# Turning the totals of a graph kernel with VectorE's 32x32 transposes

### Which function is being tuned?

```python
z = jnp.einsum('nc,kco->nko', x, W)
msg = jnp.zeros((src.shape[0], W.shape[2]), x.dtype)
for s in range(basis.shape[1]):
    msg = msg + basis[:, s, None] * z[src, wi[:, s]]
agg = jax.ops.segment_sum(msg, dst, num_segments=n)
cnt = jax.ops.segment_sum(jnp.ones((dst.shape[0],), x.dtype), dst, num_segments=n)
agg = agg / jnp.clip(cnt, 1.0)[:, None]
return agg + x @ R + b
```

### Which lines change?

In a layer one product with `fold` as its weights sums the four groups of partitions of `R` into bank 7 (32 partitions, 512 columns), and VectorE transposes the 32x32 blocks into `rts`. In the first phase VectorE transposes `R` itself, without a product; the degrees, from the second 32 partitions, are packed by a small ScalarE copy and stored by a DMA of their own. The stores are rows of 2 KB (in the first phase two pieces of 1 KB, and two of 32 bytes for the degrees). In a layer VectorE's transpose stands behind chunk 4, and ScalarE's store has moved from before chunk 4 to before chunk 6. The two tiles `row_hot` and `picked` move into the shared buffer.

```diff
-            def store_rows(n, own, cols, bank, stored):
-                act.wait_ge(rt_ready, n + 1)
-                if due(stored):
-                    act.wait_ge(rows_stored, stored)
-                nc.scalar.copy(rts[own, 0:cols], ps[own, bank, 0:cols]).then_inc(rt_out, 1)
-                act.wait_ge(rt_out, n + 1)
...
             def l0_rows(i):
-                store_rows(i, slice(64, P), 8 * CELL0, 7, 16 * i)
-                act.dma_start(cells_at(first_rows, i, 2), rts[64:P, :].rearrange("p (q f) -> p q f", q=8)
+                act.wait_ge(rt_out, i + 1)
+                to = first_rows[ds(i * STEP, STEP), :].rearrange("i (h f) -> i h f", h=2)
+                act.dma_start(to[:, :, 0:HALF_F], rts[0:CH, 0:ROW].rearrange("p (h f) -> p h f", h=2)
                               ).then_inc(rows_stored, 16)
+                deg = rts[CH:2 * CH, ROW:ROW0]
+                nc.scalar.copy(deg, rts[CH:2 * CH, 0:ROW].rearrange("p (s c) -> p s c", c=CH)[:, :, 0]
+                               ).then_inc(deg_out, 1)
+                act.wait_ge(deg_out, i + 1)
+                act.dma_start(to[:, :, HALF_F:HALF0], deg.rearrange("p (h s) -> p h s", h=2)).then_inc(rows_stored, 16)
...
-                    if ch == 4 and with_rows:
+                    if ch == 6 and with_rows:
                         l1_rows(l, i - 2)
...
             def l1_rows(l, i):
-                n = (l + 1) * STEPS + i
-                store_rows(n, slice(0, P), P, 7, rows0(path) + 16 * (n - STEPS))
-                act.dma_start(cells_at(agg_rows, i, 4), rts[:, 0:P].rearrange("p (q f) -> p q f", q=4)
-                              ).then_inc(rows_stored, 16)
+                act.wait_ge(rt_out, (l + 1) * STEPS + i + 1)
+                act.dma_start(agg_rows[ds(i * STEP, STEP), :], rts[0:CH, 0:ROW]).then_inc(rows_stored, 16)
...
+            def turn_first(n):
+                dve.wait_ge(R_ready, n + 1)
+                if due(n):
+                    dve.wait_ge(rows_stored, 32 * n)
+                v.transpose(rts[:, 0:ROW], R[0:2 * CH].rearrange("p s i -> p (s i)")).then_inc(rt_out, 1)
+
+            def turn_layer(l, i):
+                dve.wait_ge(rt_ready, l * STEPS + i + 1)
+                dve.wait_ge(rows_stored, rows0(path) + 16 * (l * STEPS + i))
+                v.transpose(rts[0:CH, 0:ROW], ps[0:CH, 7, :]).then_inc(rt_out, 1)
...
                     if ch == 2 and with_scan:
                         scan(n - 2, prior + LINKS1, P)
+                    if ch == 4 and with_scan:
+                        turn_layer(l, i - 2)
...
-            def totals_by_cell(n, first):
+            def totals_by_cell(n):
                 pe.wait_ge(R_ready, n + 1)
-                if due(n):
-                    pe.wait_ge(rt_out, n)
-                if first:
-                    for q in range(8):
-                        tr = nc.tensor.matmul(ps[64:P, 7, CELL0 * q:CELL0 * q + CELL0], R[:, 2 * q:2 * q + 2, :].rearrange("p s i -> p (s i)"),
-                                              ident[:, 0:CELL0], start=True, stop=True, tile_position=(0, 64))
-                else:
-                    for q in range(4):
-                        tr = nc.tensor.matmul(ps[:, 7, CH * q:CH * q + CH], R[:, 4 * q:4 * q + 4, :].rearrange("p s i -> p (s i)"), fold[:],
-                                              start=True, stop=True)
-                tr.then_inc(rt_ready, 1)
+                nc.tensor.matmul(ps[0:CH, 7, :], fold[:], R[:].rearrange("p s i -> p (s i)"), start=True, stop=True,
+                                 tile_position=(0, 0)).then_inc(rt_ready, 1)
```

More of the change, by code:

```diff
@@ L37 @@
 ROW = J * CH
-CELL0 = CH + 1
-ROW0 = J * CELL0
+ROW0 = ROW + J
+HALF0 = ROW0 // 2
+HALF_F = ROW // 2
 TPW = (2, 3, 5, 6)
@@ L130, in graph_kernel @@
         row_of = sb("row_of", [P, PK, P])
-        row_hot = sb("row_hot", [P, PK, WB, P])
         col_hot = sb("col_hot", [P, PK, J])
-        picked = sb("picked", [P, J, CH])
         tile_of = sb("tile_of", [P, NB])
@@ L172, in graph_kernel @@
         last = sb("last", [P, J])
-        rts = sb("rts", [P, 8 * CELL0])
+        rts = sb("rts", [2 * CH, ROW0])
         xw = sb("xw", [P, WB, ROW])
@@ L235, in graph_kernel @@
         xm, at = part(at, (16, GROUP, CH))
+        row_hot, at = part(at, (PK, WB, P))
+        picked, at = part(at, (J, CH))
+        assert at <= BIG
         first_own, at = part(0, (WB, ROW0))
@@ L280, in graph_kernel @@
         part_ready, R_ready, rt_ready, rt_out = sem("part_ready"), sem("R_ready"), sem("rt_ready"), sem("rt_out")
-        rows_stored = sem("rows_stored")
+        rows_stored, deg_out = sem("rows_stored"), sem("deg_out")
         agg_in = sems("agg_in", WB)
@@ L305, in rows0 @@
         def rows0(path):
-            return 16 * path.steps
+            return 32 * path.steps
         def last_tiles(path):
@@ L647, in scalar_program @@
                     copy_block(b)
-            def store_rows(n, own, cols, bank, stored):
-                act.wait_ge(rt_ready, n + 1)
-                if due(stored):
-                    act.wait_ge(rows_stored, stored)
-                nc.scalar.copy(rts[own, 0:cols], ps[own, bank, 0:cols]).then_inc(rt_out, 1)
-                act.wait_ge(rt_out, n + 1)
-            def cells_at(table, i, slots):
-                return table[ds(i * STEP, STEP), :].rearrange("i (q s f) -> s i q f", q=J // slots, s=slots)
             def first_layer(i, f):
@@ L918, in scan @@
                     dve.wait_ge(R_ready, n)
-                    dve.wait_ge(rt_ready, n)
+                    dve.wait_ge(rt_out, n)
                 v.tensor_tensor(goes[own], carry[own].unsqueeze(1).to_broadcast([parts, J, STEP]),
@@ L1017, in l0_step @@
                         at = at + SCAN
+                        turn_first(i - 1)
                 sum_inputs(i, 6)
@@ L1047, in vector_program @@
             steps[0] += SCAN
+            turn_first(STEPS - 1)
             GATHERS = 3 if path.narrow else 1
@@ L1112, in first_sums @@
                 dve.wait_ge(agg_in[b], 16 * GATHERS)
[L1113 to L1116, removed]
+                own = first_own[:, b, :].rearrange("p (h f) -> p h f", h=2)
+                beside = first_beside[:, b, :].rearrange("p (h f) -> p h f", h=2)
+                total = agg[:, b, :].rearrange("p (h f) -> p h f", h=2)
+                degree = rcnt[:, J * b:J * b + J].rearrange("p (h f) -> p h f", h=2)
                 if path.narrow:
-                    link(v.tensor_tensor(total, own[:, :, 0:CH], beside[:, :, 0:CH], ALU.add))
-                    link(v.tensor_tensor(degree, own[:, :, CH], beside[:, :, CH], ALU.add))
-                else:
-                    link(v.tensor_copy(total, own[:, :, 0:CH]))
-                    link(v.tensor_copy(degree, own[:, :, CH]))
+                    link(v.tensor_tensor(total, own[:, :, 0:HALF_F], beside[:, :, 0:HALF_F], ALU.add))
+                    link(v.tensor_tensor(degree, own[:, :, HALF_F:HALF0], beside[:, :, HALF_F:HALF0], ALU.add))
+                else:
+                    link(v.tensor_copy(total, own[:, :, 0:HALF_F]))
+                    link(v.tensor_copy(degree, own[:, :, HALF_F:HALF0]))
                 yb, xb, ab = nodes_of(y, b), nodes_of(xw, b), nodes_of(agg, b)
@@ L1194, in l1_step @@
                             dve.wait_ge(col_hot_ready, n1 + 1)
-                        v.tensor_tensor(picked[:], ps[:, 6, :].rearrange("p (j c) -> p j c", c=CH),
+                        v.tensor_tensor(picked, ps[:, 6, :].rearrange("p (j c) -> p j c", c=CH),
                                         col_hot[:, k, :].unsqueeze(2).to_broadcast([P, J, CH]), ALU.mult
@@ L1198, in l1_step @@
                         dve.wait_ge(pick_out, 2 * PK * n1 + 2 * k + 1)
-                        v.tensor_reduce(xg[:, QUART * (ch // 2) + PICK, :], picked[:].rearrange("p j c -> p c j"),
+                        v.tensor_reduce(xg[:, QUART * (ch // 2) + PICK, :], picked.rearrange("p j c -> p c j"),
                                         AX.X, ALU.add).then_inc(pick_out, 1)
@@ L1225, in vector_program @@
                 steps[0] = base1 + STEPS * per1 - 2 * SCAN
-                for n in ((l + 2) * STEPS - 2, (l + 2) * STEPS - 1):
-                    scan(n, steps[0], P)
+                for i in (STEPS - 2, STEPS - 1):
+                    scan((l + 1) * STEPS + i, steps[0], P)
                     steps[0] += SCAN
+                    turn_layer(l, i)
                 for par in range(2):
@@ L1414, in third_layer, with l0_step @@
                 tr.then_inc(tpw_ready[q % 8], 1)
-            def l0_step(i, groups, with_totals):
+            def l0_step(i, groups):
                 def item_sums(q):
@@ L1452, in l0_step @@
                 l0_degrees(i)
-                if with_totals:
-                    totals_by_cell(i - 1, True)
                 if groups == 7:
@@ L1465, in tensor_program @@
                 third_layer(0, q)
[L1466 to L1470, removed]
+            l0_step(0, 7)
```

(10 more changed lines are left out.)

### What did one profiled run look like?

One profiled execution on the slowest core, in us unless ns is written; L12 is line 12 of the kernel. 1 busy time (PEld: TensorE's weight loads), 2 busy tenths in 40 slices (PEclk: granted clock), 3 DMA queues, 4 the chain that ended last, 5 costly groups with the idle time before them and its releaser, 6 DMA issues.

```text
span 20574.9 us, 186425 instructions
## 1 busy us (share of the span) xinstructions
PE 15215.7 (74%) x56679; PEld 8238.0 (40%) x56679; DVE 11308.5 (55%) x19047; ACT 3320.2 (16%) x4009; POOL 11379.3 (55%) x12003
## 2 busy tenths in 40 slices
PE   7788888888867777777766767767776767777776
PEld 3333333433334444444433434444443444444443
DVE  5566555665555555555555555555555555555555
ACT  1111111111111111111111111111111111111111
POOL 4455555555545555555555555555554555555554
PEclk6666776676778888888888888888887888888888
DMA  1000000000010000000010000000001000000001
GB/s 33 13 15 15 15 15 15 15 15 15 15 23 17 17 16 16 16 16 16 17 24 16 16 17 16 17 17 16 16 16 24 16 17 16 17 17 16 16 16 23
DMA packets 977323, 353.01 MB, mean 17 GB/s; under 512 B 701604, under 2 KB 968821, under 8 KB 977013
## 3 DMA queue, kind: packets, MB, share of 16 engines
q0 software_dynamic: 386208, 210.78, 6.2%
q1 hardware_dynamic: 385724, 112.32, 2.5%
q10 hardware_dynamic: 205336, 29.28, 1.0%
HBM read 314.88 MB, written 36.56 MB: 17 GB/s over the span
## 4 chain that ended last, share of the span: by engine, by line
PE 49%; another core or an unknown queue 29%; issue 13%; ACT 5%; DVE 3%; ACTq 1%; DMA 0%; POOL 0%; SPq 0%; DVEq 0%; POOLq 0%
PE ps L1516 17%; PE ps L1504 16%; PE ps L1412 6%; PE ps L1527 4%; ACT big L753 3%; PE ps L1428 3%; PE ps L1401 2%; PE ps L1395 2%; ACTq L760 1%; DVE big L1009 1%; ACT big L677 1%; ACT rts L654 0%; PE ps L1385 0%; ACT big L667 0%
## 5 line engine op out<-in xcount | busy, mean ns | idle before, releaser
L540 POOL DMA_INDIRECT xg<-x_rows,idx x8790 | 8308.4, 945 | 6070.6 <-DVE big L1203 3479.9
L1504 PE MATMUL ps<-big 128*128 128x256 f32 x18816 | 5046.2, 422 | 951.5 <-ACT big L753 889.7
L1186 DVE TENSOR_TENSOR big<-ps,onehot 128x1024 f32<-128x1024 f32 x2352 | 2867.2, 1219 | 5018.9 <-remote 3333.9
L1504 PEld LDWEIGHTS ps<-big 128*128 128x128 f32 x18816 | 3869.7, 212 | 2800.4 <-issue 2269.0
L540 POOL DMA_INDIRECT xg<-in_x,idx x3125 | 2980.9, 954 | 2786.9 <-issue 1802.8
L1527 PE MATMUL ps<-big,w_taps 128*32 128x512 f32 x9408 | 1566.1, 744 | 3153.0 <-issue 3135.9
L753 ACT COPY big<-ps 128x1024 f32<-128x1024 f32 x2352 | 2353.9, 1013 | 8416.5 <-PE ps L1504 5307.2
L1516 PE MATMUL ps<-xw,row_hot 128*128 128x512 f32 x8232 | 3667.8, 597 | 16.3 <-DVE picked L1195 10.5
L1412 PE MATMUL ps<-w,big 65*128 65x256 f32 x6272 | 2423.2, 527 | 197.1 <-DVE big L1009 187.8
L1516 PEld LDWEIGHTS ps<-xw,row_hot 128*128 128x128 f32 x8232 | 1543.1, 190 | 1968.4 <-issue 1944.7
L1412 PEld LDWEIGHTS ps<-w,big 65*128 65x128 f32 x6272 | 1514.3, 259 | 1905.6 <-issue 1518.4
(11 more groups left out here) (139 smaller groups left out, 6721.7 us busy)
## 6 DMA issues: line engine op xcount, KB each, us to landing
xg<-x_rows,idx POOLq DMA_INDIRECT x8790
xg<-in_x,idx POOLq DMA_INDIRECT x3125
row_of<-pick_rows SPq DMA_DIRECT2D x294, 128.0 KB
agg_rows<-rts ACTq DMA_DIRECT2D x294, 64.0 KB
meta<-in_coord_t SPq DMA_DIRECT2D x294, 48.0 KB
idx<-in_src_t SPq DMA_DIRECT2D x784, 8.0 KB
big<-in_rad SPq DMA_DIRECT2D x196, 64.0 KB
meta<-meta_items SPq DMA_DIRECT2D x392, 32.0 KB
```

The lines of the kernel that those rows point to most:

```text
L540: return nc.gpsimd.indirect_dma_start(out=dst_tile, out_offset=None, in_=table, in_offset=bass.IndirectOffsetOnAxis(ap=index, axis=0))
L1186: v.tensor_tensor(bm[:, ring], hat_outer[:, its].rearrange("p n c b -> p n (c b)").unsqueeze(3) .to_broadcast([P, 4, 16, J]), onehot[:, it ...
L1504: tr = nc.tensor.matmul(ps[:, 2 * (ch % 2) + r // 2, 256 * (r % 2):256 * (r % 2) + 256], xm[:, at].rearrange("p a c -> p (a c)"), bm[:, at ...
```

### What were the times without the change?

| | before |
|---|---|
| runs, us | 20500.83, 20572.2, 20594.79; median 20572.2 |
| the profiled execution, us | 20576.7 |
| its span, us | 20574.9 |
| busy: TensorE, VectorE, GpSimd, ScalarE | 74%, 55%, 55%, 16% |
| chain that ended last | TensorE 49%, unknown releaser 29%, issue 13%, ScalarE 5%, VectorE 3% |
| granted TensorE clock, 6000 to 10000 us (a layer) | 0.85 |
| store copies in 6000 to 10000 us | 81, first at 6069.7, last at 9984.5 |
| DMA packets | 977,323, of which under 512 bytes 701,604 |
| ScalarE's queue of stores | 205,336 packets, 29.28 MB |

### What did the forecast say?

Waiting, most likely on the 30 gathers a step, bounds the kernel. Gains of 294 and 50 us, and up to 1500 us from an earlier signal, stood behind 20,200 us (18,900 to 21,000); no explicit sum was given.

### Faster or slower?

Change in run time: +5.2%.

| | before | after |
|---|---|---|
| median of 10 runs, us | 20587.1 (20483.93 to 20655.94) | 21639.68 (21612.49 to 21672.12) |
| ratio, 95% interval | 1 | 1.0517 (1.0497 to 1.0538) |
| first phase, first scan to last, us | 5673 | 5681 |
| the three layers, first scan to last, us | 4662, 4657, 4685 | 5039, 5048, 5038 |
| mean distance of two scans in a layer (its first 96), us | 48.6 to 48.9 | 52.7 |

The change made the kernel slower by 5.2%, and all of it lies in the layers: about 4 us in each of the 294 layer steps. The first phase, where VectorE transposes as well, takes the same time. (The scans are VectorE's, one a step; their starts are read from one trace of each kernel.)

A forecast was written before the change was run, and what follows sets the result against it.

The forecast's parts named there:

- weighing of that wait: Layer steps: VectorE's wait for the totals inside its order breaks up the gather train; an earlier signal wins up to 1500 us.
- an earlier signal of the totals: Layer steps: if the totals' signal comes earlier, 1 to 5 us a step are won, up to 1500 us.
- The way to a slower kernel: Layer steps: signal still 11 us late, VectorE's remaining work starts only then; about 5 us a step, 22,000 us; slower 0.27.
- VectorE does not fill a step: Layer steps of about 49 us: neither TensorE, nor VectorE, nor the copies fill one; waiting bounds it.
- What bounds the layers: Layer steps: 30 gathers a step, 37 us with issue, and their landing most likely set the step.
- the change leaves the gathers alone: Layer steps: the 30 gathers a step, 37 us, which most likely set the step, are untouched by the change.
- The sizes of the moved work: Layer steps: one product of 512 columns, 1 us, and one transpose, 0.7 us, replace four short products and a copy.
- Dropping the copy, the hand-over and the store pieces of 128 bytes: Layer steps: removing these, with 512 store pieces beside the gathers, may give 1 us a step, 294 us.
- the first phase at 50 us: First phase: eight products leave TensorE, a transpose joins VectorE; about 0.5 us of 98 steps, 50 us.

### Why was the prediction wrong?

The forecast was 20,200 us, between 18,900 and 21,000; measured were 21639.68 us beside 20587.1 before.

**The main cause.** The change made VectorE wait for TensorE's totals in the middle of its own order, before it forms the inputs (`bm` and `xm`) of the later chunks of a step, which release the next gathers. Adding that wait alone to the kernel before, with nothing else of the change, took 1.0421 times as long (21373.68 us beside 20502.09), some four fifths of the loss. Moving the wait and the transpose behind the last chunk, with every instruction of the change still there, took 20462.51 us, 0.998 times the kernel before: the loss was gone. In the layers GpSimd's pauses between gathers grew from 6070.6 to 7222.1 us, 3.9 us a step, while the gathers took 8308.4 and 8292.6 us.

**The step that failed** is the weighing of that wait. The prediction saw that VectorE would now wait inside its order and that this breaks up the train of gathers, but judged it more likely to gain: an earlier signal of the totals would win 1 to 5 us a step. The signal did come earlier. In the step at 9500 us VectorE started its transpose at 9549.21 us, right behind the product of the totals (9548.01 us and 1.04 us long), where before the signal had come 11 us late. But being on time won nothing, for VectorE then stood 9.2 us a step until TensorE had done what comes ahead of the totals in its order: the second of the step's two picks (14 products that fetch source rows) and the products of chunks 2 and 3. This term, TensorE's own work before the signal, was not in the prediction. The lateness had not gone either. It had moved to the next step's scan, where VectorE waits 16.0 us a step instead of 2.6.

**The way to a slower kernel** was named, as VectorE's remaining work starting only behind the totals, at 22,000 us (5 us a step), with a chance of 0.27; the median times give 3.6 us a step (1053 / 294). Its reason was half right, since the price is paid although the signal is punctual. The prediction said that VectorE does not fill a step, which is so: before, it waited 5018.9 us at `bm`. But it waited there after having finished the step's inputs and the next step's masks (in one step by 9050 us, ahead of the totals' signal at 9052.1). The wait in mid-order uses up that lead.

**TensorE's clock** is part of the price, and the prediction did not have it. The granted clock in 6000 to 10000 us was 0.85 before and 0.80 after, 0.81 with the wait alone and 0.86 with the wait behind the last chunk; so it follows from the order too. In the step at 9500 us TensorE was busy 5.4 of the 18 us from 9514 to 9532, its granted clock fell to 0.50 (the lower of its two levels), and the second pick, which follows, ran at 0.50 until 9541 us and took 8.95 us. In a step before, the pick ran at 1.00 (9030 to 9036 us) and took 6.17. Over all steps the second pick took 8.20 us on average, beside 7.40 with the wait alone and 6.18 before, and it lies in what VectorE waits for. How much of the loss is the clock and how much the mere order was not separated.

**What bounds the layers** was half right. The prediction took the 30 gathers a step with their landing to set the step. With 16 gathers the changed kernel's step fell from 52.7 to 34.2 us, so it does hang on them, though not on their own time alone: they and their issue fill some 37 us of a step, and before the change GpSimd already waited 3479.9 us in the layers, 11.8 us a step, for VectorE's inputs. The prediction added that the change leaves the gathers alone, and that fell: in the step at 9500 us GpSimd paused 5.78 us for inputs that had become late.

**The small terms.** The sizes of the moved work were right: the product took 1.05 us a step and the transpose 0.70. The gains were over-sized. Dropping the copy, the hand-over and the store pieces of 128 bytes was put at 294 us, and the first phase at 50 us. With the wait and the transpose behind the last chunk, where all of this is dropped, the kernel took 40 us less than before, not clear of the spread of the runs. With a copy on ScalarE in place of VectorE's wait and transpose it took 123 us less (20378.88 us). The first phase took 5681 us instead of 5673. The Trainium skill, "DMA: Bandwidth & Descriptors", section "Why small descriptors are slow (HBM only)", says that small descriptors carry a fixed cost each. The trace agrees as far as the queue's share fell from 1.0% to 0.6% with the packets, but in the steps of the layers no wait is put down to these stores. At the end of the first layer, where GpSimd does wait for the last one, it landed in 3.11 us before and 1.62 us after.

**The remaining 0.7 us a step** between the wait alone (1.0421) and the whole change (1.0517) is close to the transpose's 0.70 us, which stands in VectorE's order right behind the wait; the second pick's further 0.80 us would cover it as well. Neither was tried by itself, so the split stays open.

### What carries over to other kernels?

An engine that is idle 45% of the time, as VectorE was here, may still be the wrong one to wait on a partner in mid-order: ask what it forms behind the wait, and who is released by that. When work moves to another engine, try its wait behind everything that others need from that engine; here the place of one line was worth 5% (1.0517 and 0.998 times the kernel before). And price a new wait by the partner's work that must come first (9.2 us a step here), not by the length of the moved instruction (0.70 us).

### What did the runs show of the hardware that was not expected?

While GpSimd's gathers run in a long train (one behind the other, 22 or 23 in a row in most steps of the kernel after), TensorE's signals come late and its products come apart. The products of chunk 7 in the kernel after, and the ScalarE copy that waits for them (timeline):

```profile
9504.27 1.99 PE L1502 MATMUL ps<-big 128*128 128x256 f32 x8
...
9518.60 0.58 PE L1502 MATMUL ps<-big 128*128 128x256 f32 x1 [2.41 <-issue]
...
9522.81 1.01 ACT L748 COPY big<-ps 128x1024 f32<-128x1024 f32 x1 [18.42 <-remote]
```

They were recorded as done at 9506.3 us (a matmul's end is modelled in the profile) and their reader started at 9522.8; meanwhile single products of the next chunk stood up to 2.4 us apart with no wait between them that the profile shows. SyncE is slow in the same stretches. Its register moves ahead of the index loads, in the kernels before, after, and after with half of the gathers (minimum/median/maximum ns):

```profile
L402 SPq MOVE idx<-in_src_t x770: 2/29/1472, 70.0 to 20397.0; - x193
```

```profile
L404 SPq MOVE idx<-in_src_t x770: 2/691/1397, 74.4 to 21509.0; - x193
```

```profile
L406 SPq MOVE idx<-in_src_t x770: 2/29/1398, 73.9 to 16048.5; - x193
```

A move that takes 29 ns takes 691 ns at the median in the kernel after, and 29 ns again with 16 gathers a step instead of 30. The kernel before has the same 30 gathers and still 29 ns, because its index loads mostly start behind a train, and those of the kernel after inside one. In one step of each (timeline, before and after):

```profile
9006.27 0.94 POOL L540 DMA_INDIRECT xg<-x_rows,idx  x1 [0.30 <-issue]
9009.63 1.96 SPq L402 DMA_DIRECT2D idx<-in_src_t  x2
```

```profile
9514.36 9.80 SPq L404 DMA_DIRECT2D idx<-in_src_t  x2
9515.14 0.95 POOL L542 DMA_INDIRECT xg<-x_rows,idx  x1 [0.30 <-issue]
```

The Trainium skill, "SBUF — State Buffer", section "Who interferes with whom", says that a DMA never contends with a compute engine. That is about SBUF's ports, and no run here tells whether they have a part in it; what the runs show is that TensorE's signals depend on the gathers all the same: VectorE's wait before its scan, which is released by TensorE's products, was 4703.7 us in all with 30 gathers a step and 29.5 us with 16. By which path the gathers hold up TensorE and SyncE was not found.
